# Constant matmuls into unread PSUM banks in a vision tower's idle TensorE steps

## The chip, the cores and the metric

One core of a Trainium2 chip runs the kernel. The metric is the device time of one execution in microseconds (us); a comparison takes medians of several executions. A profile of one execution goes with it: it records each instruction's engine, start and duration, and the clock that TensorE was granted.

TensorE (PE) multiplies matrices and writes to PSUM banks only; each matmul (MATMUL) goes with a load of its stationary operand (LDWEIGHTS, the row PEld). DVE and ACT are the vector and the scalar engine, POOL (GpSimd) issues the indirect DMAs, SP the plain ones. Each engine runs its own instructions in the order of the program and waits on semaphores that others raise.

## The reference

Sixteen images of 128 x 512 are cut into 8 x 8 patches, 1024 tokens of 64 features each; then one block of attention and one mixture of experts:

```
h = patches(x) @ W.T + b + pos_embed                  # 16 x 1024 x 64
n = layernorm(h); xi = n.reshape(16, 64, 1024)        # channels by positions
K, Q, V = Wk xi + bk, Wq xi + bq, Wv xi + bv          # 8 heads of 8 channels
K = softmax(K, over positions); Q = softmax(Q, over the head's channels)
att = (K V^T per head)^T Q                            # linear attention
h = h + (Wr att + br + xi).T
n = layernorm(h)
p = softmax(n @ gate_w + gate_b); keep the 2 largest of 16, normalised
out = h + sum over the 2 experts of p_e * (silu(n w1_e) * (n w2_e)) @ w3_e
```

## The kernel before, in words

The images go in 8 pairs; a pair m has two images side by side in the 128 partitions. All engines walk through the same loop of steps, `for s in range(SPAN)`, and each issues in a step what belongs to it; semaphores keep them in order. Pair m starts at step 12 m (`STEPS = 12`) and has an attention step k = s - 12 m from 0 to 15: `EMBED` (0, 1), `NORM1`, `MEAN`, `KEYS`, `KTURN`, `QUERIES`, `VALUES`, `CONTEXT`, `QTURN`, `ATTEND`, `NORM2`, `LOGITS`, `RANK`, `BASE`, `OWNER`. So pair 1's embedding shares steps 12 and 13 with pair 0's `LOGITS` and `RANK`. Behind `BASE` DVE writes `place`, the row of each token in a table sorted by expert, and POOL scatters the tokens there: 32 indirect DMAs of pair m (L407), from step 12 m + 15 on, spread over six steps. SP loads the sorted rows back in groups of four tiles.

The experts' part of pair m is 12 groups, one per step, from step `LAG` + 12 m on, with `LAG = 23`; the last group stands at step 118. In TensorE's step s, with g = s - 23, the order is: `project_in(g)` (rows times w1 and w2 into `h_ps`, L1021), `turn_hidden(g - 1)` (L1029), the early part of the attention steps (`attend_early`: first half of an embedding, `CONTEXT`, `QTURN`, `ATTEND`, `LOGITS`, `RANK`, `BASE`, `OWNER`), `turn(g + 1)` (the next rows, L1007), the late part (`attend_late`: second half of an embedding, `MEAN`, `KEYS`, `KTURN`, `QUERIES`, `VALUES`, the small product of `CONTEXT` at L992, `NORM2`), `project_out(g - 1)` (L1036). Of `QUERIES` and `VALUES` each has two groups, which begin with a matmul of `ones_r` on `qv_bias` (L984), 512 columns in fp32r. Other matmuls in fp32 appear in the profile as two instructions each.

ACT's step is: copy y of group g - 2, tanh of g, copy the turned hidden of g - 1, copy the turned rows of g + 1, then attention. POOL starts a step only when the rows of that step's group are turned (`rowsT_ps_ready`), and then issues its scatters (pair m's columns at step 12 m + 15 on) and its gathers of finished rows (L421; from step 12 m + 45 on, for the last two pairs 39 and 38). ACT and DVE weigh and add up what was gathered, SP stores it.

Before step 23 no group runs, and a step holds attention work only; behind step 99 the last pair's attention is done, and a step holds one group only. `wide_ps` and `side_ps` hold the attention's results; `h_ps` is written by `project_in` alone.

Of the kernel before, what the change touches and what calls it, by code (L numbers as in the profile page):

```python
# [23 lines left out]
PAIRS = IMAGES // 2  # L24
# [16 lines left out]
STEPS = 12  # L41
EMBED = (0, 1)
NORM1, MEAN = 2, 3
# [3 lines left out]
LAST_STEP = 15  # L47


LAG, SCATTER = 23, 15  # L50
# [11 lines left out]
GROUPS_ALL = GROUPS * PAIRS  # L62


def vit_kernel(nc, x, tok_w, tok_b, pos, wk, bk, wq, bq, wv, bv, wr, br, gate_w, gate_b, w1, w2, w3, out):
# [3 lines left out]
    with ExitStack() as ctx:  # L69
        def sb(name, shape, dt=F32):  # L70
            return ctx.enter_context(nc.sbuf_tensor(name, shape, dt))

        def bank(name, width=512):
            return ctx.enter_context(nc.psum_tensor(name, [P, width], F32))

        def sem(name):
            return ctx.enter_context(nc.semaphore(name))
# [4 lines left out]
        ones_r = sb("ones_r", [P, P], F32R)  # L82
# [28 lines left out]
        qv_bias = sb("qv_bias", [P, 2, 2, P], F32R)  # L111
# [70 lines left out]
        place = [sb(f"place{n}", [P, 2, COLS], U32) for n in range(RING)]  # L182
# [18 lines left out]
        h_ps = bank("h_ps", 1024)  # L201
        hidT_ps = bank("hidT_ps")
        y_ps = bank("y_ps")
        wide_ps = bank("wide_ps", 1024)
# [14 lines left out]
        S = {n: sem(n) for n in names}  # L219
# [8 lines left out]
        WEIGHTS = 7 + 6 + 2 + 2 + 10 + 2 + 1 + 2 + 3  # L228
        SMALL_DMAS = 8 + 2 + 1 + 8 + 2 + 1

        def steps_at(s):

            for m in range(PAIRS):
                k = s - STEPS * m
                if 0 <= k <= LAST_STEP:
                    yield m, k
# [8 lines left out]
        def wait(eng, name, count):  # L245

            if count > 0:
                eng.wait_ge(S[name], count)

        def wait_on(eng, signal, count):  # L250
            if count > 0:
                eng.wait_ge(signal, count)
# [614 lines left out]
        def _(pe):  # L867
            te = nc.tensor
# [8 lines left out]
            def setup_rest():  # L877
                pe.wait_ge(S["small_in"], 16 * SMALL_DMAS)
                pe.wait_ge(S["tok_centered"], 3)
                for n in range(4):  # L880
                    mm = te.transpose(side_ps[:, n * E:(n + 1) * E], proj_in[:, n, :, :].rearrange("o d c -> o (d c)"),
                                      ident[0:E, 0:E])
                mm.then_inc(S["proj_turned"], 1)
# [68 lines left out]
            def attend_late(m, k):  # L952
# [41 lines left out]
                if k == NORM2:  # L994
# [3 lines left out]
                        mm = te.transpose(wide_ps[:, t * P:(t + 1) * P], z[:, t, :, :].rearrange("p b e -> p (b e)"), ident[:, :])  # L998
                    mm.then_inc(S["zT_ps_ready"], 1)

            experts = {}

            def turn(g):
                wait_on(pe, rows_in[g % 3], 16 * (g // 3 + 1))
                wait(pe, "rowsT_ready", g)
                for j in range(GROUP):
                    mm = te.transpose(turn_ps[:, j * P:(j + 1) * P], rows[g % 3][:, j, :, :].rearrange("p n e -> p (n e)"), ident[:, :])  # L1007
                mm.then_inc(S["rowsT_ps_ready"], 1)

            def project_in(g):  # L1010
                m, i = divmod(g, GROUPS)
                wait(pe, "owner_ready", m + 1)
                if g == 0:
                    pe.wait_ge(S["experts_ready"], 4)
                _, experts[g] = nc.values_load_multi_w_load_instructions(owner[m % 3][0:1, i * GROUP:(i + 1) * GROUP], engines=[te.engine],
                                                                         min_val=0, max_val=EXPERTS - 1)
                wait(pe, "rowsT_ready", g + 1)
                wait(pe, "hid_done", g)
                for j, e in enumerate(experts[g]):
                    for w, first in ((w_hi, True), (w_lo, False)):  # L1020
                        mm = te.matmul(h_ps[:, j * 256:(j + 1) * 256], rowsT[g % 2][:, j * P:(j + 1) * P],  # L1021
                                       w[:, bass.ds(e, 1), :, :].rearrange("d a n h -> d (a n h)"), start=first, stop=not first)
                mm.then_inc(S["h_done"], 1)

            def turn_hidden(g):
                wait(pe, "hid_done", g + 1)
                wait(pe, "hidT_ready", g)
                for j in range(GROUP):
                    mm = te.transpose(hidT_ps[:, j * P:(j + 1) * P], hid[g % 2][:, j, :], ident[:, :])  # L1029
                mm.then_inc(S["hidT_ps_ready"], 1)  # L1030

            def project_out(g):
                wait(pe, "hidT_ready", g + 1)
                wait(pe, "y_ready", g)
                for j, e in enumerate(experts.pop(g)):
                    mm = te.matmul(y_ps[:, j * E:(j + 1) * E], hidT[g % 2][:, j * P:(j + 1) * P],  # L1036
                                   w3_sb[:, bass.ds(e, 1), :].rearrange("h a d -> h (a d)"), start=True, stop=True)
                mm.then_inc(S["y_done"], 1)

            setup_first()  # L1040
            for s in range(SPAN):
                if s == NORM1:
                    setup_rest()
                g = s - LAG
                if 0 <= g < GROUPS_ALL:
                    project_in(g)
                if 0 <= g - 1 < GROUPS_ALL:
                    turn_hidden(g - 1)
                for m, k in steps_at(s):
                    attend_early(m, k)  # L1050
                if 0 <= g + 1 < GROUPS_ALL:
                    turn(g + 1)
                for m, k in steps_at(s):
                    attend_late(m, k)
                if 0 <= g - 1 < GROUPS_ALL:
                    project_out(g - 1)
# [23 lines left out]
```

## Time and profile before

| | |
|---|---|
| median of 3 runs | 1061.71 us |
| lowest, highest | 1058.76, 1071.87 us |
| the profiled execution | 1057.5 us |
| its span, first to last instruction | 1055.8 us |
| mean granted clock of TensorE | 0.77 |
| busy: TensorE, weight loads, DVE, ACT, POOL | 687.4, 572.0, 434.0, 336.7, 513.2 us |

The granted clock is a share of 2.4 GHz; TensorE has two levels, 1.0 and 0.5 (2.4 and 1.2 GHz), and a value between them is a mean over a stretch. A row in order of time has the start and the duration in us, the engine, the line of the program, the operation, result and operands by the program's names, the shape, and a count where equal instructions were merged; the bracket behind it has the engine's idle time before it and what ended that. "Remote" stands where the profile names no instruction that did.

### The profile page before, as it was taken

The numbers are of one execution on the slowest core, as the hardware profiler recorded it, in microseconds if no ns is written. First come the engines' busy times: TensorE is split into PE (matmuls) and PEld (weight loads), VectorE is DVE, ScalarE is ACT, GpSimd is POOL, SyncE is SP. The second block draws the span as 40 slices with busy tenths as digits, with TensorE's granted clock in tenths as the row PEclk, the third lists the DMA queues.
The fourth block names the chain that finished last, engine by engine and source line by source line (L and its number), as shares of the span: only waits on it lengthen the run. The fifth ranks groups of instructions, "written<-read, shape, count | busy, mean of one in ns | idle before, by whom it ended". The sixth has DMA issues, their size and how long they took to land.

```text
span 1055.8 us, 13753 instructions
## 1 busy us (share of the span) xinstructions
PE 687.4 (65%) x3844; PEld 572.0 (54%) x3844; DVE 434.0 (41%) x1077; ACT 336.7 (32%) x657; POOL 513.2 (49%) x540
## 2 busy tenths in 40 slices
PE   5166435977696769676967696769675757566500
PEld 3144225666665666565656565666575746555500
DVE  3735314443563346444643454446435621122301
ACT  1021102324342325332533253425332432244301
POOL 1500560055006564666466646664566466666164
PEclk9566656778997889798978897989678855777655
DMA  5940220143124222442244224422442233233111
GB/s 99 286 171 20 77 72 21 36 127 92 52 70 123 84 69 74 117 122 69 73 118 121 68 69 124 121 69 55 116 120 69 62 110 100 68 84 79 44 39 38
DMA packets 168355, 93.16 MB, mean 88 GB/s; under 512 B 99168, under 2 KB 152416, under 8 KB 168288
## 3 DMA queue, kind: packets, MB, share of 16 engines
q1 hardware_dynamic: 151904, 67.10, 24.0%
q0 software_dynamic: 16384, 25.20, 8.4%
q8 instruction: 39, 0.64, 0.3%
q14 instruction: 28, 0.23, 0.1%
HBM read 45.06 MB, written 47.19 MB: 87 GB/s over the span
## 4 chain that ended last, share of the span: by engine, by line
PE 41%; another core or an unknown queue 18%; issue 15%; DVE 13%; ACT 8%; POOL 3%; DMA 0%; ACTq 0%; SPq 0%; POOLq 0%; DVEq 0%
PE h_ps L1021 9%; PE y_ps L1036 7%; PE wide_ps L894 6%; PE hidT_ps L1029 3%; POOL sums L421 3%; PE turn_ps L1007 2%; PE wide_ps L987 2%; ACT sums L529 2%; PE wide_ps L998 1%; PE side_ps L932 1%; PE wide_ps L900 1%; ACT rowsT L505 1%; ACT hidT L518 1%; ACT tanh L512 1%
## 5 line engine op out<-in xcount | busy, mean ns | idle before, releaser
L407 POOL DMA_INDIRECT rows_scratch<-z_parts,place x256 | 246.6, 963 | 328.5 <-DVE place L823 184.5
L421 POOL DMA_INDIRECT sums<-y_scratch,place x256 | 248.8, 972 | 176.7 <-issue 67.7
L836 DVE SCALAR_TENSOR_TENSOR twice<-tanh,h_ps 128x512 f32<-128x512 f32 x96 | 65.9, 686 | 330.4 <-ACT tanh L512 254.4
L1036 PE MATMUL y_ps<-w_sb,hidT 128*128 x768 | 128.4, 323 | 65.0 <-ACT hidT L518 60.8
L1036 PEld LDWEIGHTS y_ps<-w_sb,hidT 128*128 128x128 f32 x768 | 122.5, 240 | 85.6 <-issue 84.7
L1021 PE MATMUL h_ps<-w_hi,rowsT 128*128 x384 | 133.9, 368 | 53.0 <-issue 40.4
L1021 PEld LDWEIGHTS h_ps<-w_hi,rowsT 128*128 128x128 f32 x384 | 93.6, 244 | 61.8 <-issue 61.7
L1021 PE MATMUL h_ps<-w_lo,rowsT 128*128 x384 | 122.6, 337 | 0.0
L512 ACT ACTIVATE tanh<-h_ps 128x512 f32<-128x512 f32 x96 | 57.3, 597 | 127.4 <-PE h_ps L1021 53.1
L1021 PEld LDWEIGHTS h_ps<-w_lo,rowsT 128*128 128x128 f32 x384 | 95.0, 247 | 0.1
L505 ACT ACTIVATE rowsT<-turn_ps 128x512 fp32r<-128x512 f32 x96 | 57.6, 600 | 113.5 <-PE turn_ps L1007 69.8
L523 ACT ACTIVATE y<-y_ps 128x256 f32<-128x256 f32 x96 | 36.9, 384 | 170.1 <-remote 95.8
L894 PE MATMUL wide_ps<-w_patch,x_cols 64*128 64x512 f32 x256 | 70.5, 674 | 5.6 <-DVE w_mean L574 5.5
L1029 PE MATMUL hidT_ps<-ident,hid 128*128 128x128 f32 x384 | 73.8, 327 | 0.0
L1007 PE MATMUL turn_ps<-ident,rows 128*128 128x128 f32 x384 | 71.0, 316 | 0.4 <-issue 0.4
L839 DVE SCALAR_TENSOR_TENSOR hid<-twice,h_ps 128x512 f32<-128x512 f32 x96 | 65.9, 687 | 3.3
L518 ACT ACTIVATE hidT<-hidT_ps 128x512 f32<-128x512 f32 x96 | 57.2, 596 | 20.9 <-remote 11.2
L1007 PEld LDWEIGHTS turn_ps<-ident,rows 128*128 128x128 f32 x384 | 54.1, 166 | 11.5 <-issue 11.3
L961 PE MATMUL side_ps<-w_mean,x_cols 128*128 128x16 f32 x128 | 28.8, 375 | 48.4 <-DVE owner L829 22.2
L529 ACT ACTIVATE sums<-sums,mean_all,gate 128x64 f32<-128x64 f32 x128 | 44.0, 433 | 42.2 <-DMA sums<-y_scratch,place 42.2
L1029 PEld LDWEIGHTS hidT_ps<-ident,hid 128*128 128x128 f32 x384 | 56.7, 170 | 0.0
L961 PEld LDWEIGHTS side_ps<-w_mean,x_cols 128*128 128x128 f32 x128 | 27.9, 330 | 50.3 <-DVE owner L829 23.7
(171 smaller groups left out, 918.1 us busy)
## 6 DMA issues: line engine op xcount, KB each, us to landing
rows<-rows_scratch SPq DMA_DIRECT2D x96, 256.0 KB
y_scratch<-y SPq DMA_DIRECT2D x96, 128.0 KB
rows_scratch<-tanh SPq DMA_DIRECT2D x3, 3072.0 KB, 18.4
x_in<-in_x SPq DMA_DIRECT2D x32, 128.0 KB
xi_scratch<-xi SPq DMA_DIRECT2D x16, 256.0 KB
hx<-xi_scratch SPq DMA_DIRECT2D x16, 256.0 KB
rows_scratch<-z_parts,place POOLq DMA_INDIRECT x256
sums<-y_scratch,place POOLq DMA_INDIRECT x256
```

Source lines behind the costliest of these rows:

```text
L407: gp.indirect_dma_start(rows_dram[n], bass.IndirectOffsetOnAxis(ap=place[m % RING][:, r, j:j + 1], axis=0), z_parts[m % 2][:, j // 2, j % ...
L421: gp.indirect_dma_start(y_of[r][:, j // 2, j % 2, :], None, y_dram[m % 3], bass.IndirectOffsetOnAxis(ap=place[m % RING][:, r, j:j + 1], ax ...
L505: sc.activation(rowsT[g % 2][:, :], turn_ps[:, :], ACT.Copy).then_inc(S["rowsT_ready"], 1)
L512: sc.activation(tanh[:, :, :], h_ps[:, :].rearrange("p (j n h) -> p j n h", j=GROUP, n=2)[:, :, 0, :], ACT.Tanh, scale=0.5).then_inc(S["ta ...
L518: sc.activation(hidT[g % 2][:, :], hidT_ps[:, :], ACT.Copy).then_inc(S["hidT_ready"], 1)
L836: ve.scalar_tensor_tensor(twice[:, :, :], tanh[:, :, :], 1.0, halves[:, :, 0, :], ALU.add, ALU.mult).then_inc(S["twice_done"], 1)
L839: ve.scalar_tensor_tensor(hid[g % 2][:, :, :], twice[:, :, :], 0.5, halves[:, :, 1, :], ALU.mult, ALU.mult).then_inc(S["hid_done"], 1)
L894: te.matmul(wide_ps[:, b * 512:(b + 1) * 512], x_cols[half, j, :], w_patch[half, j, :, :].rearrange("p t e -> p (t e)"), start=(j == 0), s ...
L1007: mm = te.transpose(turn_ps[:, j * P:(j + 1) * P], rows[g % 3][:, j, :, :].rearrange("p n e -> p (n e)"), ident[:, :])
L1021: mm = te.matmul(h_ps[:, j * 256:(j + 1) * 256], rowsT[g % 2][:, j * P:(j + 1) * P], w[:, bass.ds(e, 1), :, :].rearrange("d a n h -> d (a ...
L1029: mm = te.transpose(hidT_ps[:, j * P:(j + 1) * P], hid[g % 2][:, j, :], ident[:, :])
L1036: mm = te.matmul(y_ps[:, j * E:(j + 1) * E], hidT[g % 2][:, j * P:(j + 1) * P], w3_sb[:, bass.ds(e, 1), :].rearrange("h a d -> h (a d)"), ...
```

## The change

TensorE gets a function `spin`, which issues matmuls of `ones_r` on `qv_bias`, 128 x 128 on 128 x 512 in fp32r, into a bank that nothing reads at that time. It does so in two stretches of steps. In steps 4 to 21 (the attention of pairs 0 and 1, with no group yet) it is called twice, with 7 matmuls ahead of `attend_early` and 7 ahead of `attend_late`, into the first half of `h_ps`. In steps 100 to 118 (one group each, no attention) it issues none at the first place and 5 at the second, between `turn(g + 1)` and `project_out(g - 1)`, into the first half of `wide_ps`. In step 4 it first waits for `weights_done`, as its operands are set up on DVE. The other engines' programs are as before.

```diff
+            def spin(s, count):
+
+                if NORM1 + 2 <= s < LAG - 1:
+                    place = h_ps[:, 0:512]
+                elif s > STEPS * (PAIRS - 1) + LAST_STEP and s < LAG + GROUPS_ALL:
+                    place = wide_ps[:, 0:512]
+                else:
+                    return
+                if s == NORM1 + 2:
+                    pe.wait_ge(S["weights_done"], WEIGHTS)
+                for _ in range(count):
+                    te.matmul(place, ones_r[:, :], qv_bias[:, :, :, :].rearrange("p j n c -> p (j n c)"), start=True, stop=True)
+
             experts = {}
...
                     turn_hidden(g - 1)
+                spin(s, 7 if s < LAG else 0)
                 for m, k in steps_at(s):
                     attend_early(m, k)
                 if 0 <= g + 1 < GROUPS_ALL:
                     turn(g + 1)
+                spin(s, 7 if s < LAG else 5)
                 for m, k in steps_at(s):
                     attend_late(m, k)
```

## Rows read from the trace of the kernel before

**Rows 1.** The page's first line: span and number of instructions.
```profile
span 1055.8 us, 13753 instructions
```

**Rows 2.** Table by stage; columns: stretch, length, busy, TensorE's clock, DMA share, GB/s.
```profile
48.00:112.00 64.00, 45.70 (x190) 31.26 (x190) 25.74 (x70) 11.91 (x16) 0.00 (x0) 0.69 0.29 108
112.00:174.00 62.00, 28.74 (x104) 22.15 (x105) 14.73 (x39) 6.86 (x11) 30.87 (x32) 0.59 0.21 64
...
850.00:984.00 134.00, 76.67 (x389) 69.08 (x387) 31.43 (x68) 43.46 (x97) 86.67 (x92) 0.68 0.33 85
984.00:1006.00 22.00, 14.04 (x64) 12.57 (x64) 6.48 (x15) 8.94 (x21) 0.00 (x0) 0.58 0.15 36
```

**Rows 3.** In order of time, TensorE, 186 to 201 us: start, duration, line, operation.
```profile
186.22 0.41 PE L1021 MATMUL h_ps<-w_lo,rowsT 128*128 x1
...
187.50 0.41 PE L1021 MATMUL h_ps<-w_lo,rowsT 128*128 x1
...
199.95 0.28 PE L1021 MATMUL h_ps<-w_lo,rowsT 128*128 x1
...
200.66 0.28 PE L1021 MATMUL h_ps<-w_lo,rowsT 128*128 x1
```

**Rows 4.** In order of time, TensorE, pair 0; brackets: idle time before, releaser.
```profile
48.00 3.59 PE L961 MATMUL side_ps<-w_mean,x_cols 128*128 128x16 f32 x16 [21.56 <-DVE qv_bias L638]
51.43 3.76 PE L968 MATMUL wide_ps<-hx,proj_k 128*128 128x512 f32 x4
58.13 1.97 PE L974 MATMUL wide_ps<-ident,kexp 128*128 128x128 f32 x8 [2.94 <-ACT kexp L467]
61.22 0.79 PE L984 MATMUL wide_ps<-qv_bias,ones_r 128*128 128x512 f32 x1 [1.11 <-ACT kT L471]
...
65.11 0.50 PE L984 MATMUL wide_ps<-qv_bias,ones_r 128*128 128x512 f32 x1
...
69.17 2.05 PE L911 MATMUL side_ps<-kT,vals 128*128 128x128 f32 x16 [1.39 <-ACT vals L477]
...
73.72 1.48 PE L916 MATMUL wide_ps<-ident,qs 128*128 128x128 f32 x8 [1.63 <-DVE qs L708]
76.31 0.80 PE L926 MATMUL wide_ps<-turn_cols,hx 128*128 128x130 f32 x2 [1.11 <-ACT kexp L483]
...
82.08 0.39 PE L927 MATMUL side_ps<-mix,kexp 128*128 128x130 f32 x2
89.17 1.97 PE L998 MATMUL wide_ps<-ident,z 128*128 128x128 f32 x8 [6.71 <-DVE z L736]
92.25 3.62 PE L932 MATMUL side_ps<-gate_cols,squares 128*128 128x32 f32 x16 [1.11 <-ACT squares L491]
...
102.53 0.20 PE L937 MATMUL side_ps<-ones,hot_sum 128*16 128x1 f32 x2 [0.16 <-DVE hot_sum L780]
...
109.27 0.69 PE L945 MATMUL side_ps<-earlier,tiles_all 16*128 16x256 f32 x2
```

**Rows 5.** In order of time, POOL, DVE and TensorE, 111 to 160 us.
```profile
112.38 1.17 POOL L407 DMA_INDIRECT rows_scratch<-z_parts,place  x1 [66.81 <-DVE place L823]
...
151.74 0.95 POOL L407 DMA_INDIRECT rows_scratch<-z_parts,place  x1 [0.30 <-issue]
...
157.37 0.42 DVE L691 TENSOR_REDUCE qmax<-wide_ps 128x32 f32<-128x256 f32 x1 [7.52 <-remote]
...
159.51 3.72 PE L911 MATMUL side_ps<-kT,vals 128*128 128x128 f32 x16 [6.69 <-ACT vals L477]
```

**Rows 6.** In order of time, TensorE and POOL, 905 to 941 us.
```profile
907.00 0.60 PE L1007 MATMUL turn_ps<-ident,rows 128*128 128x128 f32 x4
...
910.65 0.94 POOL L421 DMA_INDIRECT sums<-y_scratch,place  x1 [0.31 <-issue]
...
914.00 0.94 POOL L421 DMA_INDIRECT sums<-y_scratch,place  x1 [2.41 <-remote]
...
937.40 0.94 POOL L421 DMA_INDIRECT sums<-y_scratch,place  x1 [2.51 <-remote]
```

## The prediction

> **What bounds the kernel now.** I read the page's head first (span and instruction count), then the table by stage, then TensorE's instructions in order of time through the first two pairs, then the last steps on all engines. The profiled execution spans 1055.8 us [rows 1]; its own time is 1057.5, so 1.7 us lie around the span, and it stands 4.2 us below the median of 1061.7 (three runs, 1058.8 to 1071.9).
>
> The table by stage shows where the two kinds of step that the change fills lie [rows 2]. From 48 to 174 us pairs 0 and 1 go through their attention and no expert group runs yet: TensorE is busy for 45.7 of 64 us and 28.7 of 62 us, and the granted clock is 0.69 and 0.59 of full speed, a mixture of 1.2 and 2.4 GHz. From 850 to 984 us the last pair's attention is over, the clock is 0.68, and POOL is busy for 86.7 of 134 us. Until 1006 us the last groups drain at 0.58, and then 32 gathers on POOL end the kernel without TensorE.
>
> Two things bound these stretches. In the head it is one chain that passes from engine to engine: TensorE multiplies, DVE or ACT works on the result, TensorE waits for that. Every row of TensorE with a bracket behind it names such a wait [rows 4], and nothing runs beside pair 0 that could cover a delay. In the tail it is POOL and signals that come late. POOL's gather at 914.00 waits for the signal of a turn whose rows ended at 907.60 (907.00 plus 0.60); POOL itself was free from 911.59 (910.65 plus 0.94), and the 2.41 us until 914.00 are put down to "remote", not to TensorE [rows 6]. The head has the same thing once: in pair 1's queries DVE waits 7.52 us for "remote" until 157.37, although the matmuls that it reads were through by then, and a run of 32 scatters on POOL goes before, the first at 112.38, the last from 151.74 to 152.69 us [rows 5]. So a TensorE result that falls into a long POOL run is often seen only when the run is over. That is read from a few rows; what carries it I don't know.
>
> **The change, part by part.** It adds 18 x 14 = 252 matmuls of 512 columns in steps 4 to 21 and 19 x 5 = 95 in steps 100 to 118, each with its weight load, on TensorE alone. Nothing is removed; no DMA, no signal and no work for another engine is added. The new wait on `weights_done` costs nothing: TensorE passed the same wait in step 3, ahead of the group at 48.00 [rows 4]. The banks are idle: `h_ps` has no group before step 23, `wide_ps` none after step 95.
>
> *Price of one.* The same operands at half the width: at the low clock seven such matmuls start 0.213 us apart (186.22 to 187.50, six steps), at the full clock 0.118 us (199.95 to 200.66) [rows 3]. Half of 0.213 is 0.107, so 0.011 us is added at the full clock whatever the width. For 512 columns I get 0.43 us cold and 0.213 + 0.011 = 0.224 us warm: a call of seven is 3.0 or 1.57 us, a step of fourteen 6.0 or 3.1 us. The bound above is the row of a single one of full width, from its start to its end: 0.79 us cold (61.22) and 0.50 warm (65.11) [rows 4].
> The Trainium skill, "TensorE: Matmul & The Clock Gate", section "Wait — 56ns, not 53.3ns?", has 426.7 and 215.7 ns for matmuls of 512 columns. By that a warm call of seven would be 1.51 us, and the sixteen warm calls that are paid below would come to about 1 us less; the rows of this trace are used.
>
> *What a warm clock gives.* Half the time, roughly, as 0.213 and 0.118 us show [rows 3]; the rows halved are the cold ones of pair 0 [rows 4]. Keys 3.76 to 1.9 (1.9 gained), k's turn 1.0, queries from 61.22 to 65.11, the last of it warm already, 1.2, q's turn 0.45 (it is partly warm already), the attention product from 76.31 to 82.47 (32 rows), 6.2 to 3.8 us, as its last rows are warm already (2.35), z's turn 1.0, logits 1.9. Sum **9.8 us**. The embedding of pair 1 between logits and counts gains nothing, as DVE's choice of experts lasts as long (TensorE waits 0.16 us for it at 102.53).
>
> *What the matmuls cost, pair 0.* They stand in TensorE's queue ahead of the step's real work, so a call costs what is left of it after the wait that was there already. Idle times are those in brackets [rows 4].
> Step 4: fourteen directly behind the means, no idle there, clock still low: 6.0. Step 5: 3.1 against 2.94, 0.2. Step 6: 3.1 against 1.11, 2.0. Step 7: 3.1 against none, 3.1. Step 8: 1.57 against 1.39, 0.15. Steps 8 and 9: seven, the small product, seven are 3.6 us behind the context product, where DVE's chain to q takes 2.5 (71.2 to 73.72): 1.1. Step 10: two calls against 1.11: 2.0. Steps 10 and 11: three calls, 4.7, against 6.71: none. Step 12: 1.57 against 1.11: 0.45. Steps 12 and 13: two calls and the warm embedding (half of the 6.6 us in which it stands today, with its last part warm already: 3.9), 7.0, against DVE's 6.65 (95.87 to 102.53): 0.35. Steps 13 and 14: two calls between the counts and the bases at 109.27, where TensorE never waited: 3.1. Sum **18.5 us**, net **+8.6 us** when the bases are done. DVE's `place` and the input of pair 1's keys hang on that, so POOL's 32 scatters and pair 1's attention start 8.6 us later.
>
> *Pair 1.* Its waits are like pair 0's, but it has slack: its queries are taken up only when POOL's run is over [rows 5], and that run has moved by 8.6 us. Up to there I take no further change. Behind it come context, q's turn and attention product: warm they gain 1.7, 0.3 and 2.3 and pay 1.3 and 0.45, net -2.5; cold, as the long wait for the late signals lets the clock fall, they pay up to 4. I take +0.5, as the row nearest to it, pair 1's context product at 159.51 (3.72 us, against 2.05 of pair 0), is cold today and only seven matmuls would precede it. Head: **+9 us**, bounds +5 to +14. Every later step follows the head one to one, as the engines run in lockstep from there.
>
> *Tail, steps 100 to 116.* POOL sets the pace: the wait in front of its gather at 914.00 comes again at 937.40, three steps and 23.4 us later, and 16 indirect DMAs of 0.94 us with 0.31 before each are 20 us of that [rows 6]. The five matmuls lie behind the turn of the next group, 1.1 to 2.1 us, and once in three steps TensorE has nothing from then (907.6) until after 914; that wait hides them and also lets the clock fall again. In the two other steps they delay the next turn, but POOL is not waiting there. Bounds: POOL's idle of 23.4 - 20 = 3.4 us could vanish, 3.4 x 5 = 17 us; or a turn slips into POOL's run and is seen late, 2 us per three steps, +10. I take 0, since POOL's DMAs don't change.
> *Steps 117 to 119* have no POOL work: the clock is 0.58 there and TensorE busy for 14.0 of 22 us [rows 2]. Two calls of five cold ones cost at most 2.1 each, the second beside ACT's copy; an earlier rise of the clock could give back as much: -2 to +3, I take **+1**.
>
> Sum: 1057.5 + 9 + 1 = 1067.5. I forecast **1067 us**, 0.5% over the median, which no measurement of this kernel can tell from nothing (about 2% can).
>
> **The rivals.**
> *A. The idle takes them all up.* If the engines behind TensorE have slack that the rows don't show, only step 4's 6.0 us is paid, and both pairs gain: 9.8 in pair 0, and in pair 1 keys 1.8, turn 0.9, queries 1.2, context 1.7, attention 2.3, together 7.9. 1057.5 + 6.0 - 17.7 = **1046 us**, and 1029 with the 17 us of the tail. For it: 0.59 to 0.69 of the clock in the head leaves much to gain. Against it: the waits that would hide the calls are mostly 1.1 to 1.6 us, no longer than one call.
> The Trainium skill says in the same page, section "What's actually happening", that the low rate is the default and activity releases it; that is this rival's mechanism, and the trace agrees that dense stretches such as 61 to 65 us are followed by warm ones.
> *B. The clock stays low in the head (slower).* Place: the waits between the calls of steps 4 to 21. Price: fourteen are then 6.0 us against the same waits; pair 0 pays 6.0, 3.1, 4.9, 6.0, 1.6, 3.9, 4.9, 2.3, 1.9, 1.0, 6.0 = 42 us with no gain, pair 1 about 20, **1119 us**. It decides against me once about a third of the calls run cold (+21 us). Against it: the row at 65.11 is warm after some 4 us of dense work.
> *C. It does nothing to the time.* Every call falls beside a wait and the clock is as before: **1058 us**.
>
> **How the numbers follow.** Forecast 0.67, A 0.21, B 0.07, C 0.05. The forecast's own bounds are 1057.5 + 5 - 2 = 1060 and 1057.5 + 14 + 10 = 1081; downwards I take in A's time without the tail. Range 1046 to 1081. Under 1040 (faster by over 2%) lies the part of A with the tail's gain: 0.06. Over 1083 lie B and a little of the forecast's upper end: 0.08. Within: 0.86.
>
> **What would show it.** The granted clock from 48 to 174 us near 1.0 instead of 0.69 and 0.59; the keys of pair 0 start some 6 us later (near 57.4) and last 1.9 us; the first scatter near 121 instead of 112.4; the three-step period of the tail still 23.4 us and its clock still below 0.8. I am wrong if the first scatter comes no later (A), if the head's clock isn't higher (B, C), or if the tail's period moves by more than 1 us, as then the late signals depend on what TensorE does.

## Result and the profile after

The changed kernel takes 1078.26 us, the kernel before 1068.11 (medians of ten executions each; 1071.67 to 1089.03 and 1058.76 to 1075.6). The ratio, which leaves out executions more than 1.5% above their kernel's fastest, is 1.0105, with a 95% interval of 1.006 to 1.015: slower by about 1%. The forecast was 1067 on a profiled execution of 1057.5, a ratio of 1.009. So the difference of the medians, 10.2 us, came out as forecast, and the level did not, since the profiled execution of before lies 10.6 us below the median of ten. The profiled execution of after is 1083.94, 5.7 above its own median; the two traces therefore differ by 26 us where the medians differ by 10, and a stage's difference between them needs care.

Only TensorE's program differs between the two kernels. The table by stage of the kernel after answers to [rows 2]; columns: stretch, length, busy time of TensorE, weight loads, DVE, ACT and POOL, granted clock, DMA share, GB/s. The stretches end at the same events as there.

```profile
48.00:121.00 73.00, 71.17 (x347) 54.02 (x348) 26.57 (x70) 11.97 (x16) 0.41 (x1) 0.94 0.26 96
121.00:190.00 69.00, 43.88 (x200) 34.72 (x199) 13.92 (x38) 6.87 (x11) 30.45 (x32) 0.78 0.19 58
874.00:1008.00 134.00, 87.89 (x485) 78.37 (x485) 31.40 (x68) 43.06 (x96) 87.81 (x93) 0.80 0.31 82
1008.00:1030.00 22.00, 13.21 (x74) 12.10 (x74) 6.46 (x15) 9.26 (x22) 0.94 (x1) 0.75 0.20 51
```

Pair 0's clock rose from 0.69 to 0.94, and its stage still grew from 64 to 73 us. Pair 1's stage grew from 62 to 69 us at a clock of 0.78 instead of 0.59. The tail has the same length at 0.80 instead of 0.68. So a higher clock went with a longer head. (Cold and warm mean, here and below, at the lower and at the full level of the clock.) Pair 0 step by step, TensorE of the kernel after in order of time (against [rows 4]; L1012 is the constant matmul):

```profile
51.18 5.98 PE L1012 MATMUL h_ps<-qv_bias,ones_r 128*128 128x512 f32 x14
...
56.99 1.88 PE L968 MATMUL wide_ps<-hx,proj_k 128*128 128x512 f32 x4
...
61.98 1.03 PE L974 MATMUL wide_ps<-ident,kexp 128*128 128x128 f32 x8
...
66.11 0.40 PE L984 MATMUL wide_ps<-qv_bias,ones_r 128*128 128x512 f32 x1
...
68.12 3.61 PE L1012 MATMUL h_ps<-qv_bias,ones_r 128*128 128x512 f32 x14
71.56 0.40 PE L984 MATMUL wide_ps<-qv_bias,ones_r 128*128 128x512 f32 x1
...
95.27 1.09 PE L998 MATMUL wide_ps<-ident,z 128*128 128x128 f32 x8 [1.82 <-DVE z L736]
...
117.49 0.69 PE L945 MATMUL side_ps<-earlier,tiles_all 16*128 16x256 f32 x2
```

Nearly every bracket of before is gone: the calls have filled the waits and run over. The keys last 1.88 us instead of 3.76, but start 5.6 us later; the bases start at 117.49 instead of 109.27.

Now pair 1, several engines of the kernel after in order of time, from POOL's first scatter to the turn of group 0 (L1020), the transpose of rows with which the experts' part begins:

```profile
120.59 1.17 POOL L407 DMA_INDIRECT rows_scratch<-z_parts,place  x1 [74.99 <-DVE place L823]
...
140.58 1.09 PE L974 MATMUL wide_ps<-ident,kexp 128*128 128x128 f32 x8 [1.89 <-ACT kexp L467]
...
159.95 0.96 POOL L407 DMA_INDIRECT rows_scratch<-z_parts,place  x1 [0.30 <-issue]
...
165.78 1.02 ACT L471 ACTIVATE kT<-wide_ps 128x1024 f32<-128x1024 f32 x1 [25.25 <-remote]
...
166.85 0.80 PE L984 MATMUL wide_ps<-qv_bias,ones_r 128*128 128x512 f32 x1 [20.37 <-ACT kT L471]
...
190.37 0.60 PE L1020 MATMUL turn_ps<-ident,rows 128*128 128x128 f32 x4
```

TensorE turned pair 1's k at 140.58 and was done 1.09 us later. ACT's copy of that result starts at 165.78, after 25.25 us of idle time that is put down to "remote", and TensorE waits 20.37 us for the copy. In the kernel before the same copy started as soon as the turn ended, and the turn of group 0 came 16 us earlier:

```profile
133.90 1.02 ACT L471 ACTIVATE kT<-wide_ps 128x1024 f32<-128x1024 f32 x1 [1.88 <-issue]
...
174.31 0.60 PE L1007 MATMUL turn_ps<-ident,rows 128*128 128x128 f32 x4
```

The tail's period, POOL of the kernel after (against [rows 6]), is 964.55 - 941.04 = 23.5 us, and was 23.4:

```profile
941.04 0.94 POOL L421 DMA_INDIRECT sums<-y_scratch,place  x1 [2.48 <-remote]
...
964.55 0.94 POOL L421 DMA_INDIRECT sums<-y_scratch,place  x1 [2.58 <-remote]
...
996.77 0.94 POOL L421 DMA_INDIRECT sums<-y_scratch,place  x1 [1.58 <-remote]
...
1032.92 0.94 POOL L421 DMA_INDIRECT sums<-y_scratch,place  x1 [23.97 <-DMA y_scratch<-y]
```

The last two rows bound the drain: 1032.92 - 996.77 = 36.2 us from the last short batch to the 32 last gathers, and 36.9 in the kernel before (969.57 to 1006.48).

### The profile page after: what moved, and what is told of

Read it like the earlier page. It is cut to its first block, busy times and chain, and to the rows that moved or that the text cites. A ratio compares the mean times of both kernels' runs of the same rounds, so it can differ in the third digit from the quotient of the medians.

```text
span 1082.2 us, 14447 instructions
## 1 busy us (share of the span) xinstructions
PE 748.7 (69%) x4191; PEld 624.5 (58%) x4191; DVE 433.7 (40%) x1077; ACT 336.9 (31%) x657; POOL 513.3 (47%) x540
## 4 chain that ended last, share of the span: by engine, by line
PE 44%; another core or an unknown queue 19%; issue 13%; DVE 11%; ACT 8%; POOL 3%; DMA 1%; SPq 0%; ACTq 0%; POOLq 0%; DVEq 0%
PE h_ps L1034 9%; PE y_ps L1049 6%; PE wide_ps L894 6%; PE h_ps L1012 4%; PE hidT_ps L1042 3%; PE wide_ps L987 3%; POOL sums L421 3%; PE turn_ps L1020 2%; ACT tanh L512 1%; ACT sums L529 1%; PE wide_ps L900 1%; PE side_ps L932 1%; PE wide_ps L998 1%; ACT rowsT L505 1%
## 5 line engine op out<-in xcount | busy, mean ns | idle before, releaser
L1034 PE MATMUL h_ps<-w_hi,rowsT 128*128 x384 | 131.3, 362 | 48.7 <-issue 35.8
L1049 PEld LDWEIGHTS y_ps<-w_sb,hidT 128*128 128x128 f32 x768 | 118.6, 231 | 75.6 <-issue 73.7
L1049 PE MATMUL y_ps<-w_sb,hidT 128*128 x768 | 122.0, 312 | 56.2 <-ACT hidT L518 52.6
L1034 PEld LDWEIGHTS h_ps<-w_hi,rowsT 128*128 128x128 f32 x384 | 91.4, 238 | 57.2 <-issue 56.8
L1034 PEld LDWEIGHTS h_ps<-w_lo,rowsT 128*128 128x128 f32 x384 | 92.6, 241 | 0.0
L1012 PE MATMUL h_ps<-qv_bias,ones_r 128*128 128x512 f32 x252 | 72.3, 439 | 0.0
L1020 PE MATMUL turn_ps<-ident,rows 128*128 128x128 f32 x384 | 71.3, 317 | 0.2 <-DMA rows<-rows_scratch 0.2
L1020 PEld LDWEIGHTS turn_ps<-ident,rows 128*128 128x128 f32 x384 | 54.6, 167 | 11.9 <-issue 10.9
L1012 PEld LDWEIGHTS h_ps<-qv_bias,ones_r 128*128 128x128 f32 x252 | 51.0, 208 | 14.7 <-issue 3.7
```

What stands on the lines that cost most here:

```text
L1012: te.matmul(place, ones_r[:, :], qv_bias[:, :, :, :].rearrange("p j n c -> p (j n c)"), start=True, stop=True)
```

## Experiments

My theory was that the loss is queue time in the head, that is, time in which real work stands behind constant matmuls in TensorE's queue; the first runs split the change. They also showed that the copy of pair 1's k is what the head hangs on beyond that, and the later runs are about it. Each group of runs had another chip and its own executions of the kernel before (medians 1062.4, 1077.7, 1067.5 and 1060.4 us), so ratios are compared and times are not; even the ratios of kernels that differ little lie up to 1% apart from one group to the next. The table gives, from each trace, the idle time of ACT ahead of its copy of pair 1's turned k, POOL's first scatter and the turn of group 0; "fillers" says whether constant matmuls (the fillers) run between that first scatter and k's turn.

| kernel | fillers | idle, us | first scatter | group 0 | ratio to before, 95% interval |
|---|---|---|---|---|---|
| before | no | 1.88 | 112.38 | 174.31 | |
| e0_before | no | 2.06 | 111.55 | 172.28 | 1.0034 (0.9996 to 1.0072) |
| e2_tail | no | 2.06 | 110.62 | 172.39 | 1.0013 (0.9964 to 1.0062) |
| e7_tail15 | no | 2.05 | 110.33 | 172.19 | 1.0070 (1.003 to 1.011) |
| e9_pair0 | no | 2.06 | 120.49 | 181.37 | 1.0104 (1.0068 to 1.0141) |
| e8_fit_quiet | no | 1.86 | 102.53 | 161.67 | 0.9931 (0.9894 to 0.9968) |
| e11_fit_pause | no | 2.06 | 102.43 | 153.20 | 0.9860 (0.9817 to 0.9903) |
| after | yes | 25.25 | 120.59 | 190.37 | 1.0105 (1.006 to 1.015) |
| e1_head | yes | 26.62 | 120.45 | 190.11 | 1.0202 (1.0135 to 1.0269) |
| e3_fit | yes | 25.55 | 104.12 | 169.34 | 1.0029 (0.9988 to 1.0069) |
| e5_fit_gap | yes | 23.86 | 104.00 | 172.34 | 0.9974 (0.9942 to 1.0007) |
| e6_no18 | yes | 23.90 | 119.64 | 189.38 | 1.0171 (1.0114 to 1.0227) |
| e10_pair1 | yes | 27.08 | 111.60 | 179.66 | 1.0092 (1.0055 to 1.0129) |
| e4_after_split | yes, POOL pauses | 4.33 | 120.02 | 176.98 | 1.0064 (1.0024 to 1.0104) |

**The kernel before again (e0_before).** No edit.

> The kernel before, unchanged, with a trace of its own. It has two uses: the ratio to itself (1.000) says what a comparison of this length can tell, and its trace says how much two executions of the same program differ by stage. My theory (the head carries the whole difference; what the two traces show between the first scatter of pair 1 and the start of the tail, 14.6 us more after the change, is variation between executions): the head's times agree with the first trace within 1 us (first scatter 112.4, turn of group 0 at 174.3), and the stretch from pair 1's first scatter (215.6) to the tail (844.2), 628.6 us in the first trace, differs by 5 to 15 us. Rival (the steady steps are really slower after the change, although TensorE's program there is the same): that stretch comes out within 3 us of 628.6.

Measured: ratio 1.0034, whose interval holds 1.000 only just; some 0.4% is what such a comparison leaves open. First scatter 0.8 us earlier, turn of group 0 2.0 us earlier (a little more than I allowed). From pair 1's first scatter to the last pair's, where the tail begins, 636.3 us (209.6 to 845.9), 7.7 more than in the first trace: executions of one program differ there by such amounts, as I expected. That stretch took 643.2 us in the trace of after, 14.6 more than in the first trace of before. TensorE's program is the same there in all kernels, and over the fourteen traces the stretch lies between 628.6 and 662.8 us; what of the 14.6 is variation is not settled by single traces.

**The head alone and the tail alone (e1_head, e2_tail).** In `spin`:

```diff
-                elif s > STEPS * (PAIRS - 1) + LAST_STEP and s < LAG + GROUPS_ALL:
-                    place = wide_ps[:, 0:512]
```

is taken out for the head alone, and the other branch for the tail alone.

> The constant matmuls of steps 4 to 21 alone, none behind the last pair's attention. My theory (the price is queue time in the head): ratio 1.009 to 1.011, as the whole change; first scatter near 120.6, turn of group 0 at 185 to 192. Rival (the tail carries it, because the late signals there depend on TensorE): ratio 1.000 to 1.003. Rival (half and half): about 1.005.

> The constant matmuls behind the last pair's attention alone (five in each of steps 100 to 118). My theory (POOL sets the pace there): ratio 0.998 to 1.002, POOL's three-step period 23.4 us. Rival (the tail carries the loss): ratio 1.008 or more and a longer period. Rival (the higher clock brings the turns out of POOL's way): ratio 0.995 or less and a period below 22.4 us.

Measured: 1.0202 and 1.0013. The loss is in the head; its interval, 1.0135 to 1.0269, lies above the 1.009 to 1.011 that I named and just overlaps with that of the whole change. The tail alone does nothing that this comparison can tell (0.9964 to 1.0062). Its POOL rows are those of before, with a period of 939.03 - 915.57 = 23.5 us:

```profile
915.57 0.94 POOL L421 DMA_INDIRECT sums<-y_scratch,place  x1 [2.49 <-remote]
...
939.03 0.94 POOL L421 DMA_INDIRECT sums<-y_scratch,place  x1 [2.49 <-remote]
```

**Three times as many in the tail (e7_tail15).** 15 instead of 5, none in the head.

> No matmuls in the head, and fifteen instead of five in each of steps 100 to 118. My theory of the tail (POOL sets the pace, TensorE's extra work lies in its slack): five cost nothing; fifteen are 3.5 us warm in a step of 7.8 us, beside some 4.5 us of real work, so the slack is about used up: three-step period 23.4 to 24.5 us, ratio 1.000 to 1.006. Rival (there is more slack than that): period 23.4, ratio 1.000. Rival (TensorE is near the bound): period 26 us or more, ratio 1.015 or more.

Measured: period 963.95 - 939.93 = 24.0 us, ratio 1.007, a little above the 1.006 I allowed. In the rows the wait ahead of POOL's first batch of a period is 1.42 us instead of 2.4 to 2.6, and a third wait has come up: TensorE seems to be near the pace now. POOL's slack covers five, and it seems not quite fifteen; the interval, 1.003 to 1.011, leaves room for 1.006.

```profile
939.93 0.94 POOL L421 DMA_INDIRECT sums<-y_scratch,place  x1 [1.42 <-remote]
948.88 0.94 POOL L421 DMA_INDIRECT sums<-y_scratch,place  x1 [1.75 <-remote]
957.79 0.94 POOL L421 DMA_INDIRECT sums<-y_scratch,place  x1 [1.73 <-remote]
963.95 0.94 POOL L421 DMA_INDIRECT sums<-y_scratch,place  x1 [1.42 <-remote]
```

**Only what the waits cover (e3_fit).** The calls become a table of counts by step and place (0 ahead of `attend_early`, 1 ahead of `attend_late`); at step 3 the operands are `ident` on `ident`, 128 columns (the narrow matmuls), as the constants are not there yet:

```diff
+            FIT = {(3, 1): 72, (5, 1): 10, (6, 1): 4, (8, 0): 5, (8, 1): 1, (9, 0): 6, (10, 0): 4, (11, 1): 25, (12, 0): 4,
+                   (13, 0): 9, (15, 0): 4, (15, 1): 20, (16, 1): 16, (17, 1): 10, (18, 1): 4, (20, 0): 5, (20, 1): 1, (21, 0): 6, (22, 0): 4}
...
+                for _ in range(FIT.get((s, late), 0)):
```

> The kernel before with constant matmuls in the head alone, but only as many at each place as its wait of before can cover at 0.25 us each (10 where 2.94 us are idle, 4 where 1.11 us are, 25 where 6.71 us are, none where there is no wait), and 72 of 128 columns in the 21.5 us in which TensorE waits for DVE's constants ahead of the first means. My theory (the loss is queue time that no wait covers; a warm clock gives back 9.8 us in pair 0 and 1.6 more in its means): first scatter at 101 to 103 instead of 112.4, the keys of pair 0 last 1.9 us, ratio 0.985 to 0.993 if pair 1 keeps the gain, and up to 1.000 if its late signals eat it. Rival (filling the waits costs as such, whatever covers it, by the clock or by delaying signals): first scatter at 112 or later, ratio 1.003 or more.

Measured: the first scatter at 104.12, 7 to 8 us earlier than before, less than expected: the 72 narrow matmuls ran out too soon, TensorE idled 5.49 us ahead of the means, and means and keys of pair 0 ran cold (3.60 and 3.76 us). The ratio is 1.0029, though, above the 1.000 that I allowed. The rows say where the gain went: the copy of pair 1's k waits 25.55 us, as in the kernel after. Of the rival the late signal came, and its first scatter at 112 or later did not.

```profile
47.20 3.60 PE L961 MATMUL side_ps<-w_mean,x_cols 128*128 128x16 f32 x16 [5.49 <-DVE qv_bias L638]
...
104.12 1.17 POOL L407 DMA_INDIRECT rows_scratch<-z_parts,place  x1 [58.38 <-DVE place L823]
...
149.19 1.02 ACT L471 ACTIVATE kT<-wide_ps 128x1024 f32<-128x1024 f32 x1 [25.55 <-remote]
```

**Breaking POOL's run (e4_after_split).** The changed kernel, and in POOL's loop:

```diff
+            SPLIT = {17: ("k_ps_ready", 2), 18: ("kT_ps_ready", 2), 19: ("qv_ps_ready", 6), 20: ("qv_ps_ready", 8)}
...
+                if s in SPLIT:
+                    wait(pool, *SPLIT[s])
```

> The changed kernel, with POOL's run of 32 scatters of pair 0 broken in four places: POOL waits for pair 1's keys, k's turn, queries and values before its batches of steps 17, 18, 19 and 20. Theory L (what costs the head most beyond the forecast is that k's turn of pair 1 is signalled only when POOL's run is over): k's turn is seen within 3 us of its end, the 20 to 25 us of idle time in front of pair 1's queries shrink below 6 us, and the turn of group 0 comes at 174 to 184 instead of 190; ratio 1.000 to 1.008. Rival Q (it is the calls' own queue time in pair 1): the turn of group 0 stays at 188 or later, and POOL's pauses add to it; ratio 1.010 or more.

Measured: the copy waits 4.33 us instead of 25.25, the turn of group 0 comes at 176.98 instead of 190.37, ratio 1.0064. Theory L holds: with the run broken the long delay is gone, with the same matmuls on TensorE. Of the four waits two made POOL pause, 0.82 us for the keys and 2.43 us for k's turn. A part of the delay came back behind the second pause, from where the scatters ran on unbroken to 163: DVE's masking of the context product waits 9.29 us.

```profile
142.90 1.02 ACT L474 ACTIVATE kT<-wide_ps 128x1024 f32<-128x1024 f32 x1 [4.33 <-remote]
143.14 0.96 POOL L407 DMA_INDIRECT rows_scratch<-z_parts,place  x1 [2.43 <-remote]
...
166.00 0.29 DVE L705 TENSOR_TENSOR ctxT<-side_ps,head_mask 128x128 f32<-128x128 f32 x1 [9.29 <-remote]
```

**What stands behind k's turn (e5_fit_gap, e6_no18).** In e5 the table is

```diff
+            FIT = {(3, 1): 112, (5, 1): 10, (6, 1): 4, (8, 0): 5, (8, 1): 1, (9, 0): 6, (10, 0): 4, (11, 1): 25, (12, 0): 4,
+                   (13, 0): 9, (15, 0): 4, (15, 1): 20, (16, 1): 16, (17, 1): 10}
```

and e6 is the change with no call in step 18.

> The fitted counts again, with two edits: 112 instead of 72 narrow matmuls ahead of the first means, so that they last until DVE's constants are there; and none any more from pair 1's k's turn on. Theory F (a signal that TensorE raises during POOL's long run is held up when further matmuls stand right behind it in TensorE's queue, as the four fillers behind k's turn did): k's turn of pair 1 is seen at once, as in the kernel before, its queries start within 3 us of it instead of 25; first scatter at 99 to 102, turn of group 0 at 158 to 166, ratio 0.985 to 0.993. Rival R (what holds the signal is the run itself, some 20 us after its start, whatever stands behind): the queries still start only some 5 us after POOL's last scatter, turn of group 0 near 165 to 168, ratio 0.995 to 1.000.

> The change without its two calls in step 18 alone, that is, without the fourteen matmuls that stand between pair 1's k's turn and its queries. By queue time alone they cost at most 3 to 6 us. Theory F (the matmuls behind k's turn hold up its signal): the queries of pair 1 start within 3 us of k's turn instead of 20 to 25 us later, the turn of group 0 comes at 172 to 184 instead of 190, ratio 1.000 to 1.008. Rival R (the run holds it, whatever stands behind): queries still some 5 us after POOL's last scatter, near 165, turn of group 0 at 188 to 190, ratio 1.009 or more.

Measured: 23.86 and 23.90 us of idle time ahead of the copy, although nothing stands between k's turn and the queries that wait for the copy. My theory F is wrong; rival R's wait came in both (in e5 with the turn of group 0 at 172.34, later than the 168 I gave for R, as pair 1's attention product ran mostly cold, 6.5 us against 3.7 in e3). In e5 the first matmuls were now too many (means at 50.58 instead of 47.20), so that the first scatter gained nothing over e3.

```profile
149.26 1.02 ACT L471 ACTIVATE kT<-wide_ps 128x1024 f32<-128x1024 f32 x1 [23.86 <-remote]
```

```profile
164.93 1.02 ACT L471 ACTIVATE kT<-wide_ps 128x1024 f32<-128x1024 f32 x1 [23.90 <-remote]
```

But R does not say why the same signal came in time in the kernel before, where the turn ended 21.5 us into a run of the same length. What differs there is what TensorE did since the run began: 28 matmuls up to k's turn (16 means, 4 for the keys, 8 for the turn), against 61 to 71 in the kernels with fillers. The next three runs test that.

**A quiet stretch, and each half of the head alone (e8_fit_quiet, e9_pair0, e10_pair1).** e8 has the fitted table without its entries of steps 15 to 18 and with 84 at step 3. The other two change the branch of `spin`, e9:

```diff
-                if NORM1 + 2 <= s < LAG - 1:
+                if NORM1 + 2 <= s < STEPS + MEAN:
```

and e10, which has no matmuls in the tail:

```diff
-                if NORM1 + 2 <= s < LAG - 1:
+                if STEPS + MEAN <= s <= STEPS + KTURN:
```

> The fitted counts in pair 0 (84 narrow ones ahead of its first means), nothing at all while POOL scatters (steps 14 to 19), and a few again in pair 1's steps 20 to 22, behind the end of POOL's run. Theory N (what holds a signal up in POOL's run is how many matmuls TensorE has started since the run began; the kernel before had 28 when it raised k's turn of pair 1 in time, the kernels with fillers 60 to 75, and theirs came 20 to 25 us late): k's turn of pair 1 is seen in time, its queries start within 3 us of it, first scatter at 99 to 102, turn of group 0 at 158 to 164 instead of 172 to 174, ratio 0.986 to 0.993. Rival R (the run holds everything from some 20 us after its start on): queries some 5 us after POOL's last scatter, near 146, turn of group 0 at 165 or later, ratio 0.994 to 1.000.

> The change without its calls of steps 15 to 21 (pair 1's); steps 4 to 14 and the tail stay. Theory N: the first scatter still comes near 120.5 (queue time, 8 us), but k's turn of pair 1 is signalled in time, and its queries start within 3 us of it; turn of group 0 at 180 to 184 instead of 190, that is, later than before by the 8 us of pair 0 alone. Ratio 1.005 to 1.010. Rival R: turn of group 0 at 188 to 191, ratio as the whole change's, 1.010 to 1.020.

> The kernel before with the change's fourteen matmuls in each of steps 15, 16 and 17 alone (around pair 1's means, keys and k's turn). By queue time they lie mostly beside waits (5.7 us ahead of the means, 4.6 ahead of the keys, 2.9 ahead of k's turn): at most 3 us. Theory N: k's turn of pair 1 is signalled only when POOL's run is over, its queries start near 157 instead of 135, and the turn of group 0 comes at 179 to 183 instead of 172 to 174, ratio 1.005 to 1.010, although pair 0 is as before (first scatter 111 to 113). Rival Q (only queue time counts): turn of group 0 at 173 to 177, ratio 1.000 to 1.003.

Measured: theory N's rows came in all three (e8's first scatter, 102.53, lies half a microsecond beyond the range I gave, and e9's ratio of 1.0104 just above its 1.010). In e10 pair 0 is as before (first scatter 111.60), 42 matmuls are added, and the copy waits 27.08 us; in e9 the first scatter comes 8 us late, nothing is added behind it, and the copy waits 2.06 us.

```profile
111.60 1.18 POOL L407 DMA_INDIRECT rows_scratch<-z_parts,place  x1 [65.65 <-DVE place L823]
...
156.69 1.02 ACT L471 ACTIVATE kT<-wide_ps 128x1024 f32<-128x1024 f32 x1 [27.08 <-remote]
...
179.66 0.60 PE L1018 MATMUL turn_ps<-ident,rows 128*128 128x128 f32 x4
```

```profile
120.49 1.18 POOL L407 DMA_INDIRECT rows_scratch<-z_parts,place  x1 [74.95 <-DVE place L823]
...
142.22 1.02 ACT L471 ACTIVATE kT<-wide_ps 128x1024 f32<-128x1024 f32 x1 [2.06 <-issue]
...
181.37 0.60 PE L1020 MATMUL turn_ps<-ident,rows 128*128 128x128 f32 x4
```

So the head's 16 us are two halves: 8 us of queue time in pair 0 (e9: 181.37, 7 to 9 later than the three traces of before's head, 172.3 to 174.3) and 5 to 7 us of a held signal in pair 1 (e10: 179.66). The ratios of e9 and e10, 1.0104 and 1.0092, lie above 1 each, but e9's is no lower than that of the whole change; intervals 0.7% wide, which is 8 us of 1068, don't tell the parts from the whole, so the two halves rest on the traces. e8 is faster than before, 0.9931 (0.9894 to 0.9968): the warm clock is worth having where it costs no queue time. Two late signals are left in it, those of before:

```profile
102.53 1.18 POOL L407 DMA_INDIRECT rows_scratch<-z_parts,place  x1 [55.98 <-DVE place L823]
...
123.84 1.02 ACT L471 ACTIVATE kT<-wide_ps 128x1024 f32<-128x1024 f32 x1 [1.86 <-issue]
...
137.69 0.42 DVE L691 TENSOR_REDUCE qmax<-wide_ps 128x32 f32<-128x256 f32 x1 [8.24 <-remote]
...
147.48 0.42 DVE L691 TENSOR_REDUCE qmax<-wide_ps 128x32 f32<-128x256 f32 x1 [8.90 <-remote]
...
161.67 0.60 PE L1018 MATMUL turn_ps<-ident,rows 128*128 128x128 f32 x4
```

**One pause (e11_fit_pause).** The table has 93 at step 3 and ends with step 13, so e8's sixteen matmuls of steps 20 to 22 are missing; POOL's loop has the two lines of e4 with one entry:

```diff
+            SPLIT = {19: ("qv_ps_ready", 6)}
```

> The fitted counts in pair 0 as before (93 narrow ones ahead of its means), no fillers in pair 1, and one pause in POOL's run of 32 scatters: ahead of its batch of step 19 it waits for the second matmul group of pair 1's queries. Theory N (a signal is held once TensorE has started some 30 matmuls in an unbroken POOL run, and a pause sets that count back): the two long waits of DVE in pair 1's queries and values (8.24 and 8.90 us to a remote signal in the kernel with the quiet stretch) shrink to under 5 us in sum, turn of group 0 at 152 to 158 instead of 161.7, ratio 0.980 to 0.990. Rival P (the pause only moves the delay: POOL's scatters end 3 us later and hold the context product's or k's signals instead): turn of group 0 at 160 or later, ratio 0.992 to 1.000.

Measured: the lowest ratio, 0.986 (0.9817 to 0.9903, which just overlaps with e8's). Of the two long waits one is down to 4.72 us and the other has become one of 2.22 us for TensorE's own work. Their sum, 6.94 us, is over the 5 that I named for theory N; 4.72 of it is left to a remote signal. The turn of group 0 comes at 153.20, 21 us earlier than in the first trace of before and 8.5 earlier than in e8, from which e11 differs in the two counts too. POOL paid 3.47 us for its pause.

```profile
133.41 0.42 DVE L694 TENSOR_REDUCE qmax<-wide_ps 128x32 f32<-128x256 f32 x1 [4.72 <-remote]
133.65 0.96 POOL L407 DMA_INDIRECT rows_scratch<-z_parts,place  x1 [3.47 <-remote]
...
137.31 0.42 DVE L694 TENSOR_REDUCE qmax<-wide_ps 128x32 f32<-128x256 f32 x1 [2.22 <-PE wide_ps L990]
...
153.20 0.60 PE L1021 MATMUL turn_ps<-ident,rows 128*128 128x128 f32 x4
```

## Why the prediction was right, and where it was not

**The price of one.** Cold, the fourteen of step 4 took 56.99 - 51.18 = 5.8 us; 6.0 was forecast. Warm, fourteen took 71.56 - 68.12 = 3.44 us, 0.246 each, and 0.224 was forecast: the price had been scaled from rows of half the width, and what comes on top at the full clock is larger than those rows showed. The Trainium skill, "TensorE: Matmul & The Clock Gate", section "Wait — 56ns, not 53.3ns?", has 215.7 ns from start to start for matmuls of 512 columns at the full clock. The rows here, where each matmul has a weight load of its own, are 14% above that, and the measurement decides.

**Pair 0: +8.6 forecast, 117.49 - 109.27 = +8.2 measured.** The steps between hold too. The keys came 5.6 us later (6.0), k's turn 3.9 (4.3), the queries 4.9 (5.3), the values 6.5 (7.2), z's turn 6.1 (7.7). The largest miss is 1.6 us. The calls were dearer than forecast and the sum still came out, so some waits must have covered more than their brackets said; no run takes that apart. The first scatter was named for near 121 and came at 120.59.

**Pair 1: +0.5 forecast, about +8 measured. This is the step that failed.** It read: "Its waits are like pair 0's, but it has slack: its queries are taken up only when POOL's run is over, and that run has moved by 8.6 us. Up to there I take no further change." The rows of before do not bear this out. Pair 1's queries and values have four parts; DVE took up the first at 138.45 and the second at 148.96, inside POOL's run, which ends at 152.69, and only the last two behind it.

```profile
138.45 0.42 DVE L691 TENSOR_REDUCE qmax<-wide_ps 128x32 f32<-128x256 f32 x1 [7.67 <-PE wide_ps L987]
...
148.96 0.42 DVE L691 TENSOR_REDUCE qmax<-wide_ps 128x32 f32<-128x256 f32 x1 [9.63 <-remote]
```

So two long waits for a late signal stood there and not one, and k's turn and the first part of the queries ran beside the run. I took the wait at 157.37 [rows 5] as the place where the late signal falls, whatever TensorE does. The change itself moved it: with 70 instead of 28 matmuls started in POOL's run the signal of k's turn, two steps earlier, is held to the run's end (25.25 us), and queries, values and context follow behind the run instead of beside it. The traces of e9 and e10 show the two halves apart. The head's +16.1 us lies outside my bounds of +5 to +14; the medians' +10.2 lie within them, and their interval (0.6 to 1.5%, 6 to 16 us) reaches just to the traces' figure.

**Tail: 0 forecast, 0 measured.** Period 23.5 against 23.4 us, e2's ratio 1.0013. The cover that I named is POOL's pace, and e7 shows about where it ends. The clock there was to stay below 0.8 and is 0.80. The drain was +1 in the sum and is 36.2 - 36.9 = -0.7 us, inside its bounds.

**Rivals.** A (idle takes them all up) is out, as pair 0's scatter came 8 us later; e8 shows what it would have needed, calls only where a wait covers them. B (clock stays low) and C (no effect) are out by the head's clock, which was named as near 1.0 in the whole head and is 0.94 in pair 0's stage and 0.78 in pair 1's, where TensorE stands idle for 20.37 us. In the prediction a sentence about a late signal ended with "what carries it I don't know"; a mechanism whose condition is not known should have carried a rival of its own, with the 20 us that POOL's run allows as the bound of its price.

**The base.** The execution of 1057.5 us was among the shorter ones of before. With the median of ten the same sum gives 1078, which is what was measured, and that is luck in part: the sum lacks the held signal, by which the head grew 16 us in the traces and not 9, and no run shows what makes up for it in the medians. The head alone (e1) measures more than the whole change, 1.0202 against 1.0105. The prediction also held that no measurement could tell its difference from nothing; the interval of 1.006 to 1.015 does.

## To carry to other kernels

Filling an engine's idle time is free only up to the length of each wait; count per wait, and nothing where there is none. Before adding work to an engine, look for what its signals share: here harmless matmuls held up a signal for 25 us because an indirect-DMA run of another engine was going on. A long run of issues on POOL can be worth one well-placed wait if that lets the results of other engines through.

## What the runs showed of the hardware

A semaphore that TensorE raises during an unbroken run of POOL's indirect DMAs can reach its waiter late, here up to 5 us behind the run. In six kernels with fillers k's turn was seen 4.7 to 5.0 us after the end of POOL's last scatter, 22 to 26 us late; in seven without, at once; in e4, where POOL paused, 3.2 us late. It is the signal that is late and not the engine that waits: in the kernel after the semaphore's own record lies at 165.8, where the turn ended at 141.7. Some signals come inside the run, as the one at 148.96 in the kernel before. The scatters' data do not explain the release: the last packet of POOL's queue ended 0.9 us after the last scatter in each of the fourteen traces, 4 us ahead of it. The Trainium skill, "Perfetto Trace Analysis", section "DMA Instruction — SWDGE (GPSIMD)", says that the profile ends such an instruction when its descriptors are written and not when the data has moved; the trace agrees, by these 0.9 us.

How many matmuls TensorE has started since the run began goes with it; e10, which adds 42 matmuls and no signal, shows that they matter. The numbers that follow are of TensorE's signals in POOL's unbroken runs (a pause of over 1 us ends a run), up to the first late signal of each run, where the fourteen traces have the semaphore's record. Of 1,023 signals with fewer than 16 matmuls started, 19 came over 0.6 us late; with 16 to 23 it was 112 of 507, and from 24 on 526 of 647. It is not the time into the run instead: of those raised 4 to 8 us into a run, none of 97 was late with fewer than 16, and 399 of 466 were with 24 or more. It is no fixed limit: the keys' signal of pair 1 came in time in two kernels with fillers, e3 and e10, where 53 and 40 had started.

What carries the signals is open; e4 and e11 show only that the delay shrinks with a pause. One rival is untested. The timed executions have a span and a granted clock on record, so they too were recorded in some form, and the semaphores' records are lost in the same places where signals are late: of TensorE's 6,183 signals within a run of POOL's or 5 us behind it 1,309 have no record and 2,089 are late, while the other 1,461 all have a record and none is late. No run shows whether the signals are as late when nothing is recorded.

A warm clock in pair 0's keys halves them (3.76 to 1.88 us), as expected, but not in e11. There the sixteen means, after 0.78 us of idle, took 2.23 us (1.96 all warm in e8, 3.60 cold in e3), and the keys behind them 3.38, so the clock fell during the means; I don't know why.
